# Input loads, weight casts and row buffers of the first quads reordered; the closing residual moved from VectorE to ScalarE and GpSimd

## The diff under test

Rows of x: the first 16 tiles get 16 buffers (four `xs`, five `xw`, seven new `xl` in the second `lnf`), tiles 16 to 31 use nine of them in turn, later ones four as before. Tiles 4 to 7 are issued once the first `wk` quad has landed, tiles 8 to 15 once `wv` has; GpSimd issues `wk` and `wv` of quad 0 once tile 2 has landed, `wq` and `wt` once tile 7 has. The casts of quad 1 move from step 4 to steps 8 and 9, and tiles 16 to 24 are issued behind them. The statistics of tiles 16 to 31 are placed on other steps.

Last stage: ScalarE multiplies `hs` by the reciprocal root and adds the negated mean product, six tiles behind the tanh; GpSimd adds the residual (VectorE for the last two tiles). There are 16 `x1r` buffers and 12 loads ahead in place of 8 and 6.

```diff
@@ -38,6 +38,9 @@
...
 NF = 8 * NT
 NL2 = 4
+RX = 16
+XAHEAD = 12
+SLAG = 6
 FORDER = [15, 14, 13, 12] + list(range(12))
 FGROUPS = [(4 * g, 4) for g in range(7)] + [(28, 2), (30, 2)]
...
@@ -45,8 +48,18 @@
 def ln_steps():
-    return {max(4 * TS * (z // 16 - 1) + 7 * (z % 16) // 2 - 4, TS + 3 * (z - 20)): z
-            for z in range(20, NZ)}
+    return {max(4 * TS * (z // 16 - 1) + 7 * (z % 16) // 2 - 4, TS + 1 + 11 * (z - 16) // 5): z
+            for z in range(16, NZ)}
+def x_slot(z):
+    return z if z < 16 else (z - 16) % 9 if z < 32 else z % 4
+def x_prior(z):
+    return [y for y in range(z) if x_slot(y) == x_slot(z)]
...
@@ -154,8 +167,10 @@
...
     xw = [at(f"xw{i}", 1024, F32, o_wu + 4096 * i) for i in range(XW)]
+    xl = [at(f"xl{i}", 1024, F32, o_lnf1 + 4096 * i) for i in range(7)]
     def xt(z):
-        return xw[z - 4] if 4 <= z < 4 + XW else xs[z % 4]
+        return (xs + xw + xl)[x_slot(z)]
     def ln_out(z):
...
@@ -191,7 +206,8 @@
...
     cub = [at(f"cub{i}", 1024, BF16, o_qb + 2048 * i) for i in range(2)]
     hs = [at(f"hs{i}", 1024, F32, o_lnf1 + 4096 * i) for i in range(8)]
-    x1r = [at(f"x1r{i}", 1024, F32, o_lnf0 + 4096 * i) for i in range(8)]
+    x1r = [at(f"x1r{i}", 1024, F32, o + 4096 * (i % 4))
+           for i, o in enumerate(o for o in (o_lnf0, o_lnf0 + 16384, o_w, o_late) for _ in range(4))]
     l2f = [l2[3], l2[2], l2[1], l2[0]] + l2x + oft
...
@@ -413,13 +425,19 @@
             def load_x1(f):
                 t, st = FORDER[f // 2], f % 2
-                if f >= 8:
-                    sp.wait_ge(s_yst[f % 8], 16 * (f // 8))
-                sp.dma_start(out=x1r[f % 8], in_=x1d[t, 128 * st:128 * (st + 1), :]
-                             ).then_inc(s_x1r[f % 8], 16)
-            for z in range(4 + XW):
+                if f >= RX:
+                    sp.wait_ge(s_yst[f % 8], 16 * ((f - RX) // 8 + 1))
+                sp.dma_start(out=x1r[f % RX], in_=x1d[t, 128 * st:128 * (st + 1), :]
+                             ).then_inc(s_x1r[f % RX], 16)
+            for z in range(4):
+                load_x(z)
+            sp.wait_ge(s_wck[0], 16)
+            for z in range(4, 8):
+                load_x(z)
+            sp.wait_ge(s_wcv[0], 16)
+            for z in range(8, 16):
                 load_x(z)
             sp.dma_start(out=mtab, in_=masks_d).then_inc(s_small, 16)
...
@@ -437,15 +455,20 @@
...
                     sp.dma_start(out=wscr[u - 1], in_=wb[(u - 1) % 2]
                                  ).then_inc(s_wst[(u - 1) % 2], 16)
-                if G < 16 - XW:
-                    load_x(4 + XW + G)
-                if 10 <= G < 14:
-                    transpose_ln(6 + G)
-                    load_x(10 + G)
+                if G == 9:
+                    sp.wait_ge(s_wcv[1], 16)
+                    for z in range(16, 19):
+                        load_x(z)
+                if G == 11:
+                    sp.wait_ge(s_wct[1], 16)
+                    for z in range(19, 25):
+                        load_x(z)
                 if G - 5 in at_step:
                     z = at_step[G - 5]
                     transpose_ln(z)
-                    if z + 4 < NZ:
+                    if z + 9 < 32:
+                        load_x(z + 9)
+                    elif z >= 28 and z + 4 < NZ:
                         load_x(z + 4)
                 if i == 6 and 1 <= a <= 64:
...
@@ -500,16 +523,16 @@
...
                             load_final(k)
             sp.wait_ge(s_gg, NF)
-            for f in range(6):
+            for f in range(XAHEAD):
                 load_x1(f)
             for f in range(NU):
                 t, st = FORDER[f // 2], f % 2
-                if f + 6 < NU:
-                    load_x1(f + 6)
+                if f + XAHEAD < NU:
+                    load_x1(f + XAHEAD)
                 if st == 1 and f // 2 + 8 < NT:
                     load_final(f // 2 + 8)
                 sp.wait_ge(s_y, f + 1)
-                sp.dma_start(out=y[t, 128 * st:128 * (st + 1), :], in_=x1r[f % 8]
+                sp.dma_start(out=y[t, 128 * st:128 * (st + 1), :], in_=x1r[f % RX]
                              ).then_inc(s_yst[f % 8], 16)
             for i in range(8):
...
@@ -525,7 +548,6 @@
...
                                  ).then_inc(done[u % 2], 16)
-            cast_w(0)
             gp.wait_ge(s_setup, 1)
             gp.affine_select(out=identb, in_=identb, compare_op=ALU.not_equal,
...
@@ -565,15 +587,21 @@
...
                                  lnmr[w % 2][:, 0:1], ALU.mult, ALU.add).then_inc(s_l2a, 1)
+            gp.wait_ge(s_x[2], 16)
+            cast_w(0, (0, 1))
             for z in range(PRE):
                 apply_ln(z)
+            gp.wait_ge(s_x[7], 16)
+            cast_w(0, (2, 3))
             at_step = ln_steps()
             for G in range(END + TS):
                 A, i = G - TS, G % TS
-                if G < TS:
+                if PRE + G < 16:
                     apply_ln(PRE + G)
-                if G == 4:
-                    cast_w(1)
+                if G == 8:
+                    cast_w(1, (0, 1))
+                if G == 9:
+                    cast_w(1, (2, 3))
                 if G - 3 in at_step:
                     apply_ln(at_step[G - 3])
...
@@ -614,13 +642,10 @@
...
                     if m in (2, 6) and w < NU:
                         apply_l2(w)
-            for g, (f0, size) in enumerate(FGROUPS):
-                gp.wait_ge(s_frs, g + 1)
-                for k in range(size):
-                    f = f0 + k
-                    gp.wait_ge(s_x1r[f % 8], 16 * (f // 8 + 1))
-                    gp.tensor_scalar(x1r[f % 8], x1r[f % 8], 1.0, unm[g % 2][:, k:k + 1],
-                                     ALU.mult, ALU.add).then_inc(s_xn, 1)
+            for f in range(FGROUPS[-1][0]):
+                gp.wait_ge(s_xn, f + 1)
+                gp.wait_ge(s_x1r[f % RX], 16 * (f // RX + 1))
+                gp.tensor_add(x1r[f % RX], hs[f % 8], x1r[f % RX]).then_inc(s_y, 1)
         @blk.vector
...
@@ -635,7 +660,7 @@
             def ln_first(z):
                 x_landed(ve, z)
-                if 4 <= z < 16:
+                if 4 <= z < 36:
                     ve.wait_ge(s_ap, z - 3)
                 chain(ve.bn_stats(bnb[z % 4][:, 0:6], xt(z)[:, 0:512]))
@@ -875,20 +900,17 @@
...
                     if m in (2, 6) and w < NU:
                         l2_stats(w)
-            def residual(f, g, k):
+            def residual(f):
                 ve.wait_ge(s_xn, f + 1)
-                ve.scalar_tensor_tensor(x1r[f % 8], hs[f % 8], urs[g % 2][:, k:k + 1],
-                                        x1r[f % 8], ALU.mult, ALU.add).then_inc(s_y, 1)
+                ve.wait_ge(s_x1r[f % RX], 16 * (f // RX + 1))
+                ve.wait_ge(s_y, f)
+                ve.tensor_add(x1r[f % RX], hs[f % 8], x1r[f % RX]).then_inc(s_y, 1)
             for g, (f0, size) in enumerate(FGROUPS):
...
                     ve.wait_ge(s_h, f0 + k + 1)
                     full_stats(hs[(f0 + k) % 8], ubn[k % 2], umv[p][:, 2 * k:2 * k + 2])
-                    if g > 0:
-                        late = FGROUPS[g - 1]
-                        for j in range(k * late[1] // size, (k + 1) * late[1] // size):
-                            residual(late[0] + j, g - 1, j)
                 if g >= 2:
                     ve.wait_ge(s_xn, FGROUPS[g - 1][0])
...
@@ -896,7 +918,7 @@
...
             last, size = FGROUPS[-1]
             for k in range(size):
-                residual(last + k, len(FGROUPS) - 1, k)
+                residual(last + k)
         @blk.scalar
...
@@ -1061,7 +1083,16 @@
...
                 sc.copy(cuo[st], PT[2 + st]).then_inc(s_cuoe, 1)
+            def scale_h(g, k):
+                f = FGROUPS[g][0] + k
+                sc.wait_ge(s_frs, g + 1)
+                sc.activation(hs[f % 8], hs[f % 8], AF.Identity, bias=unm[g % 2][:, k:k + 1],
+                              scale=urs[g % 2][:, k:k + 1]).then_inc(s_xn, 1)
             for f in range(NU):
+                for g, (f0, size) in enumerate(FGROUPS):
+                    if f0 + SLAG <= f < f0 + SLAG + size:
+                        scale_h(g, f - f0 - SLAG)
                 sc.wait_ge(s_wo, f + 1)
                 if f >= 8:
...
@@ -1071,6 +1102,10 @@
...
                     sc.wait_ge(s_h, f + 1)
                     sc.copy(PT[f % 4], cuo[f % 2]).then_inc(s_hseed, 1)
+            for g, (f0, size) in enumerate(FGROUPS):
+                for k in range(size):
+                    if f0 + SLAG + k >= NU:
+                        scale_h(g, k)
         @blk.tensor
...
```

More of the change, by code:

```diff
@@ L243, in build_program @@
         s_cf = {n: sem("s_cf_" + n) for n in FFN}
-        s_x = [sem(f"s_ldx{i}") for i in range(4)]
-        s_xw = [sem(f"s_xw{i}") for i in range(XW)]
+        s_x = [sem(f"s_ldx{i}") for i in range(16)]
         s_tp = sem("s_tp")
@@ L301, in build_program @@
         s_xn = sem("s_xn")
-        s_x1r = [sem(f"s_x1r{i}") for i in range(8)]
```

(8 more changed lines are left out.)

## The program it belongs to

```python
x = x + layernorm(attention(layernorm(x), w_q, w_k, w_v, w_u, b_u))   # 16 heads of 64, causal

def step(c, xt):                       # layernorm(x), scanned over axis 0
    ft = sigmoid(xt @ wf.T + c @ uf.T + bf)
    it = sigmoid(xt @ wi.T + c @ ui.T + bi)
    gt = tanh(xt @ wc.T + c @ uc.T + bc)
    return ft * c + it * gt, None
c_final, _ = lax.scan(step, c0, xn)
h = tanh(einsum('tbi,oi->tbo', xn, wo) + c_final @ uo.T + bo)
x = x + layernorm(h)
```

## Where the time went without the edit

| what | value |
|---|---|
| median time of three runs | 3333.89 us |
| time of the profiled execution | 3332.13 us |
| its span on the slowest core (5) | 3330.5 us |
| TensorE (PE) busy | 3231.2 us, 97% |
| VectorE (DVE) busy | 2036.8 us, 61% |
| ScalarE (ACT) busy | 1448.7 us, 43% |
| GpSimd (POOL) busy | 426.8 us, 13% |
| the chain that ended last: PE, DMA | 92%, 5% |
| of it, the stores y<-x1r | 2% |
| all DMA, mean over the span | 150 GB/s |
| DMA in the first and the last fortieth of the span | 208 and 297 GB/s |
| an issue of x rows xs<-xg, 512 KB, to its landing | 4.8 us median |
| x1r<-x1d and y<-x1r, 512 KB, to landing | 6.8 and 7.2 us median |

### Its profile

One profiled execution on the slowest core, in us unless ns is written; L12 is line 12 of the kernel. 1 busy time (PEld: TensorE's weight loads), 2 busy tenths in 40 slices (PEclk: granted clock), 3 DMA queues, 4 the chain that ended last, 5 costly groups with the idle time before them and its releaser, 6 DMA issues.

```text
span 3330.5 us, 90138 instructions; the slowest of 8 cores (3316.8 to 3330.5 us)
## 1 busy us (share of the span) xinstructions
PE 3231.2 (97%) x29360; PEld 2481.4 (75%) x29360; DVE 2036.8 (61%) x5710; ACT 1448.7 (43%) x3233; POOL 426.8 (13%) x394
## 2 busy tenths in 40 slices
PE   4899999999999999999999999999899999999996
PEld 3677777777777777777777777777588888888842
DVE  4566666666666666666666666654455555555457
ACT  3445445445445445445445544544433232322243
POOL 3111111111111111111111111100000000000012
PEclk9999999999999999999999999999999999999998
DMA  8966777776777776677666565552522223222349
GB/s 208 212 170 155 179 172 158 182 168 163 179 167 160 181 163 165 178 168 167 156 164 174 149 167 152 147 166 79 178 80 68 83 80 76 74 77 74 102 158 297
DMA packets 406235, 499.37 MB, mean 150 GB/s; under 512 B 298848, under 2 KB 331616, under 8 KB 395296
## 3 DMA queue, kind: packets, MB, share of 16 engines
q1 hardware_dynamic: 397248, 459.91, 51.8%
q0 software_dynamic: 8416, 33.56, 6.3%
q10 hardware_dynamic: 128, 0.13, 0.0%
HBM read 390.64 MB, written 77.73 MB: 141 GB/s over the span
## 4 chain that ended last, share of the span: by engine, by line
PE 92%; DMA 5%; DVE 1%; SPq 1%; issue 1%; ACT 0%; POOL 0%; DVEq 0%; ACTq 0%; POOLq 0%
PE PB L1257 23%; PE PA L1158 23%; PE PB L1112 7%; PE PA L1097 7%; PE PA L1310 7%; PE PA L1326 7%; PE PB L1310 3%; PE PB L1326 3%; PE PA L1177 3%; PE PB L1280 3%; DMA y<-x1r 2%; DMA xs<-xg 1%; PE PB L1237 1%; PE PB L1189 1%; PE PB L1212 1%; PE PB L1200 1%
## 5 line engine op out<-in xcount | busy, mean ns | idle before, releaser
L1001 ACT ACTIVATE ex<-PA 128x512 bf16<-128x512 f32 (+13 forms) x1792 | 750.7, 423 | 1139.5 <-PE PA L1097 1137.5
L1257 PE MATMUL PB<-wb,lnf 128*128 128x256 bf16 x7168 | 932.1, 273 | 10.0 <-DVE va L798 9.3
L1158 PE MATMUL PA<-lnf,wb 128*128 128x512 bf16 (+1 forms) x4096 | 923.1, 353 | 0.1
L1257 PEld LDWEIGHTS PB<-wb,lnf 128*128 128x128 bf16 x7168 | 643.9, 98 | 78.9 <-issue 11.6
L1158 PEld LDWEIGHTS PA<-lnf,wb 128*128 128x128 bf16 x4096 | 395.2, 98 | 238.5 <-issue 1.5
L1097 PE MATMUL PA<-qb,kf 128*128 128x512 bf16 (+13 forms) x1792 | 513.4, 293 | 4.8 <-ACT ex L1001 4.6
L551 POOL TENSOR_SCALAR lnb<-xs,nm,rs 128x1024 bf16<-128x1024 f32 x219 | 261.2, 1193 | 1607.3 <-ACT rs L911 1607.3
L798 DVE CAST va<-PB 128x256 bf16<-128x256 f32 x896 | 376.4, 420 | 77.7 <-PE PB L1257 75.1
L1112 PEld LDWEIGHTS PB<-ex,va 128*65 128x65 bf16 x3584 | 306.3, 112 | 121.3 <-issue 1.4
L1112 PE MATMUL PB<-ex,va 128*65 128x256 bf16 (+13 forms) x3584 | 386.0, 230 | 0.6 <-ACT avs L922 0.5
L817 DVE CAST kf<-PA 128x512 bf16<-128x512 f32 (+1 forms) x512 | 316.4, 618 | 102.9 <-PE PA L1158 90.9
(11 more groups left out here) (188 smaller groups left out, 4070.8 us busy)
## 6 DMA issues: line engine op xcount, KB each, us to landing
xs<-xg SPq DMA_DIRECT2D x251, 512.0 KB, 4.8
wb<-wscr SPq DMA_DIRECT2D x60, 2048.0 KB, 8.5
xs<-xm SPq DMA_DIRECT2D x32, 512.0 KB, 3.8
x1d<-xs SPq DMA_DIRECT2D x32, 512.0 KB, 2.7
x1r<-x1d SPq DMA_DIRECT2D x32, 512.0 KB, 6.8
y<-x1r SPq DMA_DIRECT2D x32, 512.0 KB, 7.2
wscr<-wb SPq DMA_DIRECT2D x4, 2048.0 KB, 15.1
rbt<-rd SPq DMA_DIRECT2D x64, 128.0 KB, 4.0
```

The costliest lines, as they stand in the source:

```text
L1001: sc.activation(sub3(ex[A % NEX], 512 * pl + vs, [256, 2], [1, 256 - vs]), sub3(SP2[pl], vs, [256, 2], [1, 256 - vs]), AF.Exp, scale=1.0 / ...
L1158: mm = te.matmul(k_bank(u, k)[:, 0:w], wb[u % 2][:, 256 * dmc + 128 * hl:256 * dmc + 128 * (hl + 1)], lnf[b % 2][:, 2048 * dmc + 512 * g4: ...
L1257: mm = te.matmul(VP[G % 2], lnf[b % 2][:, 2048 * dmc + 128 * i:2048 * dmc + 128 * (i + 1)], wb[u % 2][:, 2048 + 256 * dmc:2048 + 256 * (dm ...
```

## Timing with the edit

About level: a run takes 0.45% less time than it did.

The changed kernel takes 0.9955 of the time before, with a 95% interval of [0.9941, 0.9969]: some 15 us less, of 3333.6. The median of all its runs, 3449.28 us, contains runs in which one die or both were slowed; the others, which all comparisons here use, took 3316.14 to 3319.60 us. The forecast was 3305 us, 29 us less. The sign held, half of the gain did not come.

A forecast was written before the change was run, and what follows sets the result against it. TensorE was taken to set the time except at three places: the start, 150 to 200 us, and the tail. Gains of 12, 4 and 13 us sum to 29 us, giving 3305 us; range 3288 to 3322 us.

The forecast's parts named there:

- The sign: Whole kernel: the change was forecast to make it faster, by 29 us, to 3305 us.
- The start: Before the first scores: 16 tiles and four weights in by about 60 us, scores near 74 for 85.93 us; 12 us gained.
- The hole near 150 us: TensorE idle 9.0 of 50 us between 150 and 200 us; nine buffers remove part of it; 4 us gained.
- the wait for rows: Between 150 and 200 us: nine buffers remove this wait, not that for the broadcast; 4 us counted.
- The tail: Behind the last product: twelve loads ahead fill idle DMA time, 31.7 us to the end become about 17; 13 us gained.
- tanh, statistics, scale, add and a 7 us store, about 17 us: After the last product: the work said to be left before the end of the span, about 17 us.
- The pace of the last stage: Last stage: three ScalarE instructions of 1.02 us per tile, some 3.3 us with gaps, just fit TensorE's 3.5 us.
- The rival: Last stage: GpSimd add takes 4.7 us, not 2, and sets the pace; about 3341 us; no chance of its own given.

## Afterwards

### Why the prediction had the sign right and the size wrong

The main cause of the gain is the start. With tiles 4 to 15 and the weights ordered by use and buffers for all 16 tiles, the queries of quad 0 (the first four heads) come 19.4 us earlier in the mean of the cores (58.4 for 77.8 us). With this part of the change alone the kernel took 0.9969 of the time before, 10 us less, and the whole change 0.9955, 15 us less. Half of the forecast 29 us did not come, because 8.4 us of this lead were lost again before the last stage, most of it by a longer wait for one small transfer, and because the last stage gained 3.7 us where 13 were forecast.

- **The start, forecast at 12 us.** The forecast: the rows of the first 16 tiles come sooner, as the DMA engines are no longer busy with later weights and tiles. Right in mechanism, low in size. Its own terms, all data in by 60 us and 12 us of work behind it, make 72 us and not the 74 that it gave. On the slowest core the scores begin 18 us earlier. TensorE's 14.33 us wait for the last tile is gone, and the work from that tile to the scores took 8.6 us (59.28 to 67.85) where 12.0 was taken over from before, because it now runs at the full clock: 1.00 from 60 to 80 us, where it was 0.66. Of the two levels, 1.2 and 2.4 GHz, TensorE had fallen to the lower one behind its idle time.
- **The hole near 150 us, forecast as 4 us gained.** This is the step that failed. The prediction said that nine row buffers remove the wait for rows and that only the wait for the broadcast stays; it gave that one no growth. The broadcast is SyncE's 128 KB load of quad 0's softmax row, by which VectorE multiplies before it copies the values that TensorE needs.

  By quad 3 the lead had shrunk from 19.4 to 11.5 us. Waits of 3.4 to 4.0 us on five of the cores are new, for tile 16 near 77 us; with VectorE's statistics of that tile three steps later they were gone, which gained 3.6 us at quad 3 and 1.5 us at the last stage. The larger loss is the broadcast: TensorE's longest wait between 90 and 200 us went from 6.5 to 11.6 us in the mean of the cores (5.2 to 19.0 by core), and the lower clock follows it. SyncE issued the broadcast 21 us earlier than before, which keeps up with the lead, but it took 15.8 us to land for 6.7, because SyncE now issued it 0.4 to 1.6 us behind a 2 MB store of cast weights, which before stood 17 to 27 us ahead of it.

  With only that store moved behind the broadcast, it landed in 7.4 us in the mean; but SyncE came to it 5.3 us later, so TensorE's longest wait fell to 8.0 us only and the last stage was reached 2.5 us earlier. With only the multiplication by the broadcast moved three steps back, TensorE reached the last stage 9.3 us earlier and the kernel took 3308.7 us. With only the casts of quad 3 issued behind the broadcast, SyncE issued it 13.5 us earlier, TensorE reached the last stage 10.6 us earlier and the kernel took 3307.8 to 3314.3 us.

  So the chain is: SyncE comes to the broadcast through transposes that are slow to issue beside GpSimd's casts (1.2 us in calm, up to 20.3 with casts in flight); the broadcast then queues behind the 2 MB store; VectorE waits for it before the multiplication; the copies of values that TensorE needs stand behind that. A start moved forward brings compute closer to transfers that do not get faster.
- **The tail, forecast as 13 us gained.** The forecast: with residual loads further ahead the last of them no longer comes behind the last product, and 31.7 us between that product and the end become 17 (a difference of 14.7, given as 13). Sixteen buffers and twelve loads ahead did what was said of them: the last residual load was issued 14 us before the end of the last product and not 17 us behind it, DMA moved 186 GB/s for 105 in the stretch from 3180 to 3220 us, in which it had been busy for only 0.31 of the time, and it was busy for 0.26 of the last 41 us for 0.89. But the stretch from the last product to the end shrank by 3.5 us in the mean of the cores (6.5 on the slowest). The term that was mis-sized is "tanh, statistics, scale, add and a 7 us store, about 17 us": it took 25.2 us on the slowest core. The reciprocal root of tiles 28 and 29 took 9.2 us and not 2.7 beside GpSimd's adds, and that of tiles 30 and 31 took 5.6. The store itself was faster than said, 3 us from the end of the last add to the end. With the last eight adds on VectorE the root took 2.6 us and the tail was 3.4 us shorter still, 22.1 us; no run shows what the remaining 5 us above the forecast are.
- **The pace of the last stage, said to "just fit".** Right. ScalarE's scaling took 1.24 us and not 1.02, but three instructions came round in 3.2 us, and TensorE was busy for 40.00 of the 40 us from 3220. The rival, a GpSimd add of 4.7 us that sets the pace, did not come: the add took 2.36 us, near the 2 us estimated.

The sum in measured terms, as means of the cores: 19.4 at the start, 8.4 given back before the last stage, 3.7 from there to the end, 14.7 us in all. Forecast were 12, another 4 gained, and 13. That the total is not further from the forecast is in part luck: the start gained 7 us more than said and covers a third of the 22 us that the other two steps missed by.

On the tail, the Trainium skill (SBUF — State Buffer, section "SBUF: two separate sides") says that VectorE and GpSimd share one pair of ports, an exclusive lock held for the whole instruction, which a VectorE operation needs in a 2-port mode or, against a GpSimd operation that reads SBUF, with two SBUF inputs. The trace agrees: tensor_scalar and two-input steps on 128x2 took 2.2 us each beside adds of 2.3 us and fell back to 0.16 us when the adds ended, while the statistics (one input) kept their 0.7 us throughout.

### What to carry to other kernels

When a start is pulled forward, look at the first two or three points at which an engine waits in order for a small transfer behind bulk traffic, and leave them more steps of slack: here one multiplication moved by three steps brought the last stage 9.3 us earlier, more than twice what rebuilding that stage gained (3.7 us). Look too at what now stands right ahead of that transfer in its queue: the broadcast took 15.8 us to land behind a 2 MB store and 7.4 us in front of it. Work moved from VectorE to GpSimd is not free for VectorE: in a tail where VectorE's steps are short and serial, keep GpSimd's large two-input operations out of their way: with the last eight adds taken off GpSimd the tail was 3.4 us shorter.

### What was not expected of the hardware

- A DMA transpose, issued in 1.2 us when the queues were calm, held SyncE for 20.32 us while casts of GpSimd's queue were in flight (with the last stage put back as before, on core 3). Between cores of one run such waits differ by 18.8 us, which is more than the whole change is worth.
- VectorE's instructions on 128x2 went from 0.16 to 2.2 us, almost 14 times, beside GpSimd's tensor_tensor on 128x1024 with two float32 inputs.
- After the 10.05 us of idle time TensorE's eight products took 1.86 us for 1.04, with a granted clock of 0.50 from 145 to 155 us: the lower of its levels, 1.2 GHz. On the core with the 19.0 us wait the mean clock from 80 to 200 us was 0.91, and 0.99 once the wait was down to 2.4 us.
- What stays open is why the issue of a transpose takes so long beside other transfers. With the casts of quad 3 moved away SyncE was faster, but a transpose behind the 2 MB store took 4.95 us with none of these casts issued yet; in which part of the DMA hardware the time goes, the runs do not show.
